# High copies and low subtractions of a transposed adjacency: two of 1,024 elements per block in place of four of 512

### What is the reference?

```python
def gnn(x, adj, W, b):
    deg = adj.sum(axis=1)
    dis = (deg + EPS) ** (-0.5)
    a_norm = dis[:, None] * adj * dis[None, :]
    h = a_norm @ x
    return h @ W.T + b

x = x + gnn(layernorm(x), adj, W, b)              # x: 2048 x 256, adj: 2048 x 2048, float32
x = x + two_level_top2_experts(layernorm(x))      # 4 experts, then 8 experts
```

### What does the change do?

Two PSUM banks, 1,024 elements per partition, are handled by one high copy and one low subtraction. TensorE signals once per eight transposes instead of once per four, and it waits for the low subtraction of the same half of the block before instead of that of the same quarter. The other waits count two signals per block instead of four.

```diff
--- before.py
+++ after.py
@@ -809,8 +809,8 @@
                 if some(r - 1):
                     sp.wait_ge(xn_made, r - 1)
                 sp.dma_start(xin[:, o % 2, :], x[at(r * P, P), :]).then_inc(x_loaded[o % 2], 16)
-                if some(4 * (r - 3)):
-                    sp.wait_ge(adj_transposed, 4 * (r - 3))
+                if some(2 * (r - 3)):
+                    sp.wait_ge(adj_transposed, 2 * (r - 3))
                 sp.dma_start(adj_in[o], adj[at(r * P, P), :]).then_inc(adj_loaded[o], 16)
 
             for r in range(2):
@@ -1033,15 +1033,15 @@
 
             def block_step(r, o):
                 h = (o + 1) % 2
-                for q in range(4):
-                    if q == 2 and inside(r + 1):
+                for q in range(2):
+                    if q == 1 and inside(r + 1):
                         act.wait_ge(xn_transposed, r + 2)
                         if some(r):
                             act.wait_ge(u_summed, r)
                         act.activation(xrT[:, 2 * h:2 * h + 2, :], PX[:, 0:KD, :], ACT.Copy).then_inc(xn_copied, 1)
                     if inside(r):
-                        act.wait_ge(adj_transposed, r * 4 + q + 1)
-                        act.activation(R[:, at(r * ATB + q * 4 * P, 4 * P)], Zq[:, q, :], ACT.Copy).then_inc(adj_hi, 1)
+                        act.wait_ge(adj_transposed, r * 2 + q + 1)
+                        act.activation(R[:, at(r * ATB + q * 8 * P, 8 * P)], Zq[:, 2 * q:2 * q + 2, :].rearrange("p i t -> p (i t)"), ACT.Copy).then_inc(adj_hi, 1)
                 if inside(r + 2):
                     rows_in = adj_in[(o + 2) % 4]
                     act.wait_ge(adj_loaded[(o + 2) % 4], ring(r + 2, (o + 2) % 4, 4))
@@ -1165,14 +1165,14 @@
                     dve.tensor_scalar(pdeg[:, at(r + 1, 1)].bitcast(I32), degE[:, at(r + 1, 1)].bitcast(I32), EXPONENT, None, ALU.bitwise_and)
                     dve.drain()
                     dve.reciprocal(rdeg[:, 1 - h:2 - h], pdeg[:, at(r + 1, 1)]).then_inc(deg_rounded, 1)
-                for q in range(4):
+                for q in range(2):
                     if q == 1 and inside(r):
                         dve.wait_ge(u_summed, r + 1)
                         dve.tensor_copy(u_all[:, at(r, 1), :].rearrange("p a d -> p (a d)"), Y[:, h, :]).then_inc(u_copied, 1)
                     if inside(r):
-                        dve.wait_ge(adj_hi, r * 4 + q + 1)
-                        dve.tensor_tensor(R[:, at(r * ATB + (NB * P + q * 4 * P), 4 * P)], Zq[:, q, :],
-                                          R[:, at(r * ATB + q * 4 * P, 4 * P)], ALU.subtract).then_inc(adj_lo, 1)
+                        dve.wait_ge(adj_hi, r * 2 + q + 1)
+                        dve.tensor_tensor(R[:, at(r * ATB + (NB * P + q * 8 * P), 8 * P)], Zq[:, 2 * q:2 * q + 2, :].rearrange("p i t -> p (i t)"),
+                                          R[:, at(r * ATB + q * 8 * P, 8 * P)], ALU.subtract).then_inc(adj_lo, 1)
                 if inside(r + 2):
                     dve.wait_ge(rstd_made, r + 3)
                     if some(r + 1):
@@ -1398,10 +1398,10 @@
                             ins = pe.transpose(PX[:, k, :], xn[:, h, k * P:(k + 1) * P], ident[:, :])
                         ins.then_inc(xn_transposed, 1)
                     if inside(r):
-                        if some(r * 4 + q - 3):
-                            pe.wait_ge(adj_lo, r * 4 + q - 3)
-                        for j in range(4 * q, 4 * q + 4):
-                            ins = pe.transpose(Zq[:, q, (j % 4) * P:(j % 4 + 1) * P], adj_in[o][:, j * P:(j + 1) * P], ident[:, :])
+                        if some(r * 2 + q - 1):
+                            pe.wait_ge(adj_lo, r * 2 + q - 1)
+                        for j in range(8 * q, 8 * q + 8):
+                            ins = pe.transpose(Zq[:, j // 4, (j % 4) * P:(j % 4 + 1) * P], adj_in[o][:, j * P:(j + 1) * P], ident[:, :])
                         ins.then_inc(adj_transposed, 1)
                 if inside(r + 1):
                     pe.wait_ge(xn_copied, r + 2)
...
```

More of the change, by code:

```diff
@@ L841, in group_gnn @@
                 if isinstance(g, int):
-                    sp.wait_ge(adj_transposed, 4 * NB)
+                    sp.wait_ge(adj_transposed, 2 * NB)
                 for b in range(GB):
@@ L1428, in product @@
                     pe.wait_ge(u_copied, NB)
-                    pe.wait_ge(adj_lo, 4 * NB)
+                    pe.wait_ge(adj_lo, 2 * NB)
                 a = (NB - GB + b - GB * g) * ATB
```

### What did one profiled run look like?

How to read it: one execution, slowest core, us unless ns; L and a number is a source line. 1 busy time by engine, 2 the same in 40 slices (tenths; PEclk the granted TensorE clock), 3 DMA queues, 4 the chain that set the end, 5 groups by cost and what they waited for, 6 DMA issues and landing times. The chain is left out here.

```text
span 808.2 us, 19685 instructions
## 1 busy us (share of the span) xinstructions
PE 655.1 (81%) x5550; PEld 549.9 (68%) x5551; DVE 479.6 (59%) x1314; ACT 416.4 (52%) x724; POOL 268.8 (33%) x431
## 2 busy tenths in 40 slices
PE   5677599889519899999999588248889999999941
PEld 4555488778417788888888354227768888888830
DVE  4689845675683777786455378756634444444418
ACT  6789623343415888885544033358745544455500
POOL 4566323356561132332222116622122222222220
PEclk9899899889758999999999767568999999999985
DMA  8777152553534476532120512664132221211436
GB/s 280 218 245 241 41 164 80 144 183 107 162 112 123 107 152 157 156 105 54 46 46 27 189 61 92 204 183 131 30 54 47 53 49 46 52 47 44 144 121 219
DMA packets 97802, 95.30 MB, mean 118 GB/s; under 512 B 59137, under 2 KB 83394, under 8 KB 95490
## 3 DMA queue, kind: packets, MB, share of 16 engines
q1 hardware_dynamic: 87922, 71.25, 31.5%
q0 software_dynamic: 7392, 20.23, 7.1%
q10 hardware_dynamic: 2416, 2.91, 1.2%
HBM read 58.66 MB, written 27.31 MB: 106 GB/s over the span
## 5 line engine op out<-in xcount | busy, mean ns | idle before, releaser
L1106 ACT ACTIVATE U<-Z,tprm 128x256 f32<-128x256 f32 (+1 forms) x352 | 168.2, 529 | 163.9 <-PE Z L1521 106.3
L1519 PE MATMUL Z<-xT,R 128*128 128x256 f16 (+1 forms) x704 | 182.6, 263 | 12.9 <-issue 8.5
L1521 PE MATMUL Z<-xT,R 128*128 128x256 f16 (+1 forms) x704 | 182.7, 262 | 0.0
L1520 PE MATMUL Z<-xT,R 128*128 128x256 f16 (+1 forms) x704 | 181.7, 261 | 0.0
L1301 DVE TENSOR_TENSOR rows<-U 128x512 f16<-128x512 f32 (+1 forms) x176 | 108.9, 619 | 113.7 <-ACT U L1112 110.6
L988 POOL DMA_INDIRECT ys<-yout,yid x76 | 73.9, 973 | 306.4 <-DVE yout L1275 279.9
L1533 PE MATMUL Y<-R,U 128*128 x608 | 167.3, 275 | 2.5 <-DVE yout L1275 2.5
L1534 PE MATMUL Y<-R,U 128*128 x608 | 167.2, 275 | 0.0
L1535 PE MATMUL Y<-R,rows 128*128 x608 | 167.0, 275 | 0.0
L1519 PEld LDWEIGHTS Z<-xT,R 128*128 x704 | 70.8, 101 | 28.6 <-issue 19.0
L1438 PE MATMUL Y<-U,R 128*128 128x256 f16 x256 | 74.1, 289 | 3.8 <-DVE U L1217 3.8
(11 more groups left out here) (258 smaller groups left out, 1089.5 us busy)
## 6 DMA issues: line engine op xcount, KB each, us to landing
stage<-in_L_ffn_W_dram SPq DMA_DIRECT2D x24, 1024.0 KB
stage<-in_adj_dram SPq DMA_DIRECT2D x8, 1024.0 KB, 6.2
U<-in_adj_dram SPq DMA_DIRECT2D x8, 1024.0 KB, 5.4
R<-ys SPq DMA_DIRECT2D x16, 512.0 KB, 6.8
yout<-in_x_dram SPq DMA_DIRECT2D x18, 128.0 KB, 2.2
x_dram<-yout SPq DMA_DIRECT2D x16, 128.0 KB, 2.2
pad_rows<-zeros SPq DMA_DIRECT2D x8, 256.0 KB, 5.3
R<-x_dram SPq DMA_DIRECT2D x1, 2048.0 KB, 9.3
```

Source lines behind the costliest of these rows:

```text
L1106: act.activation(hid[:, c, 0:w], Z[:, c, 0:w], ACT.Relu, bias=tprm[:, h, 2 + c:3 + c], scale=tprm[:, h, 0:1]).then_inc(hid_made, 1)
L1519: pe.matmul(z, hi, xT[:, h, k, wide], start=(k == 0), stop=False)
L1520: pe.matmul(z, hi, xT[:, h, KD + k, wide], start=False, stop=False)
L1521: ins = pe.matmul(z, lo, xT[:, h, k, wide], start=False, stop=(k == KD - 1))
```

### What were the times without the change?

| what | value |
|---|---|
| median of 3 runs | 808.3 us (806.59 to 808.47) |
| profiled execution | 810.0 us, its span 808.2 us |
| busy over the whole span | TensorE matmuls 655.1, VectorE 479.6, ScalarE 416.4, GpSimd 268.8 us |
| 18 to 92 us, 74 us long | TensorE matmuls 52.37, VectorE 62.42, ScalarE 61.66, GpSimd 42.85 us |
| 74 to 84 us, 10 us long | TensorE matmuls 6.49, VectorE 9.40, ScalarE 9.20, GpSimd 7.17 us |

### What was predicted before the run?

VectorE's instruction stream was taken to set the pace in the middle of the stage. Gains of 1.5 us (1.0 looped, perhaps 0.5 elsewhere) against 1.3 us of latency at the ends gave -0.2 us: 808.1 us, between 805.8 and 810.4.

### Did it help?

Run time stayed within half a per cent, up by 0.23%.

The changed kernel took 809.51 us (median of 20 runs, 807.81 to 811.45), the kernel before 807.4 us (20 runs, 806.14 to 809.83) on the same chip: ratio 1.0023, 95% interval 1.0016 to 1.0030, some 1.9 us slower. The profiled execution of the changed kernel has a span of 807.8 us, that of the kernel before 808.2 us; single executions of either kernel differ by up to 3.7 us, so one trace of each can't show 1.9 us in its total. The traces are read here for durations inside them, and the medians for the time.

What follows compares the result with a forecast made beforehand.

Steps and rivals of the forecast that it cites:

- The forecast sum: Whole kernel: gains of 1.5 us against added latency of 1.3 us at the ends, -0.2 us in all.
- What bounds the loop: Looped blocks: VectorE's instruction stream sets the pace, with about 1.2 us of slack ahead of its first subtraction.
- The gain in the loop: Eight looped blocks: two of four subtractions' fixed costs go, 0.12 to 0.13 us a block, 1.0 us in all.
- each hidden start: VectorE's subtractions in a row: a start saved behind the one before is worth some 0.06 us.
- The gain elsewhere: Blocks outside the loop: fewer fixed costs save perhaps 0.5 us more.
- the 1.3 us of losses: First and last block: added latency that nothing hides, some 0.5 us and 0.8 us.
- The first blocks: First block only: waiting for wider pieces loses some 0.5 us.
- The last block: End of the stage: first subtraction starts near 89.9 us, last ends near 92.5 us, 0.8 us later.
- The strongest way to slower: Most blocks: the lengthened loop from reciprocal to subtraction limits, 0.15 us for each of 16, 812.0 us; slower by over 0.3%: 0.14.

### Why the prediction had the wrong sign

**What the time is made of.** The change is slower because it widens the pieces where nothing hides their latency. With halves in the eight written-out blocks alone (the first four and the last four) the kernel took 1.0026 of the time before (1.0011 to 1.0040), 2.1 us more; with halves in the eight looped blocks alone it took 0.9993 (0.9981 to 1.0004), 0.6 us less by that ratio and no worse than 0.3 us more. The first four alone cost 1.2 us (only just clear of zero) and the last four alone 1.7 us.

**The forecast time.** It was 808.1 us from a base of 808.3, between 805.8 and 810.4, and most likely within 0.3%. The measured 809.51 us and 0.23% lie inside both, which says little: the range is wider than the change, and the median of the kernel before itself moved from 808.3 us (3 runs) to 807.4 us (20 runs). The forecast sum was -0.2 us, and the measured change is +1.9 us (a second measurement: +1.3 us), clear of zero.

**What bounds the loop: right.** The forecast was that VectorE's instruction stream sets the pace there, with about 1.2 us of slack between the first high copy and its first subtraction, and that the later copy fits into it. In the changed kernel the looped subtractions start without a wait for the copy, and a block takes 4.63 us instead of 4.74 us.

**The gain in the loop: right, its size in part by luck.** 0.12 to 0.13 us a block, 1.0 us over eight blocks, was forecast. From the first subtraction of block 4, the first looped one, to that of block 12, the first behind the loop, it is 38.06 us before and 36.94 us after, 1.1 us. But 0.36 us of this is a gap in one block of the kernel before (5.10 us instead of 4.74 us) that the forecast did not know; an ordinary block gains 4.74 - 4.63 = 0.11 us. The forecast's 0.06 us for each hidden start fits that (0.11 / 2), but not its own figures, 0.69 us for one subtraction and 0.60 us for the next in a row, which give 0.09 us. The Trainium skill, page "VectorE: DVE Perf Modes", section "The TRN2 errata — SBUF-src ops pay a fixed extra latency per instruction", gives a VectorE operation with a PSUM source 120 fixed cycles at 0.96 GHz, so two fewer would save an estimated 0.25 us a block. The trace agrees with the direction alone: it shows 0.11 us a block, and back-to-back subtractions already overlap, three of 0.68 us each taking 1.88 us.

**The gain elsewhere: the step that failed.** The forecast added "perhaps 0.5 us more" for the blocks outside the loop. Without that term its own sum would have been +0.3 us, slower. With the 1.3 us of losses it put these blocks at +0.8 us in all; with halves in them alone the kernel took 2.1 us more (0.9 to 3.2). Single steps do get shorter there, by about 0.1 us (the last block takes 2.69 us from its first subtraction instead of 2.80 us), but no net gain is left: the refill and the end, counted below with any gain in them, lose 0.85 and 0.70 us.

**The first blocks: the wrong place.** A loss of 0.5 us was put at the first block. That block's first subtraction did come later behind its transposes, and by more (16.56 - 13.50 = 3.06 us instead of 15.80 - 14.02 = 1.78 us). But the stall that follows, for late rows of x, sets when the work goes on: those rows came at 27.69, 28.32, 28.01 and 28.77 us with quarters in the first four blocks and at 26.24, 28.04, 27.82 and 27.59 us with halves, scattered but no later. What the forecast had not counted is the refill behind that stall. TensorE is at half clock there (granted 0.50 from 31 to 36 us), eight transposes take 1.97 us, and the first copy starts 2.00 us behind the first transpose instead of 1.15 us. From VectorE's statistics of the late rows to the first subtraction of block 4 the kernel takes 12.46 us instead of 11.6 us: 0.85 us, on the path. The clock goes with a part of it: of two kernels with the same halves in the first four blocks, the one whose clock was back at 1.00 from 35 to 36 us lost 0.42 us less than the one that was still at 0.50.

**The last block: right in size, one block off in place.** A delay of 0.8 us at the end was forecast, all of it in the last block. From the first subtraction of block 12 to the end of the last one it is 15.06 us instead of 14.36 us, 0.70 us. In the changed kernel the loss comes in the last block but one: its first subtraction waits 0.79 us for the copy where the kernel before had no wait, while the last block's wait only grows from 0.73 to 0.91 us. With halves in the last four blocks alone the end takes 15.42 us, 1.06 us more, and the wait rises from block to block as 0.24, 0.67 and 1.16 us while the work on later blocks leaves VectorE's stream.

**The sum.** With these, 0.85 + 0.70 - 1.1 = +0.4 us. The strongest way to slower that was named was that the longer chain from reciprocal to subtraction becomes the limit in most blocks. That did not happen in the looped blocks; VectorE's waits for the copy show it in four written-out ones, the first, the one behind the stall and the last two.

**What stays open.** The stretch from the late rows to the last subtraction shows 0.4 us of the 1.3 to 1.9 us, so about 1 us isn't placed by the traces and may lie ahead of or behind it. The kernels with halves in the first and the last four blocks alone also measured more, 1.2 and 1.7 us, than their stretch shows, 0.6 and 1.1 us, but within their intervals. One candidate is the way into the product: from the last subtraction to the first product's result it took 13.6 and 13.1 us in the two traces before and 13.8 and 14.6 us in the two after. But it took 14.1 us with halves in the loop alone, whose last blocks are those of before, so this does not follow the size of the pieces. It follows the clock: the product starts at a granted 0.50 in all eight traces, and its matmuls shorten from 0.42 to 0.27 us only 3.1 us behind the first one in the trace with 13.1 us, and 5.5 us behind it in those with 14.1 and 14.6 us. One trace of a kernel therefore can't show whether the change moves that point.

### What carries over to other kernels?

Wider pieces save start costs only where a full pipeline hides their latency; here, at the start, behind the stall and at the end, engines waited for a whole piece of the one ahead. So look for the stalls and the written-out ends first, and let the size of a piece differ between the steady part and the ends. Price the latency at the clock that the stretch has, which behind a stall was half here.

### What did the runs show of the hardware?

A looped block of the kernel before is not always 4.74 us: in both of its traces one block took 5.10 us (48.82 to 53.92, and 49.38 to 54.48), with 0.51 us in which VectorE waited for nothing that the profile shows. The three other kernels with quarters in the loop show the same gap once, in the same block. In the three traces with halves in the loop the steps from one looped block to the next are 4.61 to 4.64 us, so 0.36 us of the loop's gain of 1.12 us is the absence of that gap, which nothing here explains.

ScalarE's copy of 1,024 elements from two banks took 1.02 us, where two of 512 took 1.08 to 1.09 us; VectorE's subtraction took 1.22 us for 1,024 elements and 0.68 us for 512. Neither shows a price for crossing from one bank to the next.

Eight transposes took 1.97 us in two places of the kernel before: from 31.74 us, where the granted clock was 0.50, and in the first block from 14.02 us, where the windows view shows 1.00. What slowed the first block's is not shown.
